# Quantization cut into six pieces between the gate/up products, and a third buffer in the output projection

## What was changed

The helper that quantizes a tile is split: it now returns its six pieces, and the old name calls them all. The gate/up loop emits one piece behind each of the six products; the waits for the earlier transposes and store move to the head of the loop. In the output projection the residual tile `xres` and the sum `ra` get three buffers in place of two, with a semaphore for each; PSUM stays at two.

```diff
-        dXR = [Sem(nc, es, "dXRa"), Sem(nc, es, "dXRb")]
-        dXS = [Sem(nc, es, "dXSa"), Sem(nc, es, "dXSb")]
+        dXR = [Sem(nc, es, "dXRa"), Sem(nc, es, "dXRb"), Sem(nc, es, "dXRc")]
+        dXS = [Sem(nc, es, "dXSa"), Sem(nc, es, "dXSb"), Sem(nc, es, "dXSc")]
...
-        def emit_quant(src_ap, F, q, out_ap):
+        def quant_stages(src_ap, F, q, out_ap):
...
-            front(0)
-            front(1)
-            mid(0)
-            mid(1)
-            back(0)
-            back(1)
+            return [lambda: front(0), lambda: front(1), lambda: mid(0),
+                    lambda: mid(1), lambda: back(0), lambda: back(1)]
+
+        def emit_quant(src_ap, F, q, out_ap):
+            for st in quant_stages(src_ap, F, q, out_ap):
+                st()
...
-                 nc.sbuf_tensor("xres", [128, 2 * D], F32) as xres, \
-                 nc.sbuf_tensor("ra", [128, 2 * D], F32) as ra, \
+                 nc.sbuf_tensor("xres", [128, 3 * D], F32) as xres, \
+                 nc.sbuf_tensor("ra", [128, 3 * D], F32) as ra, \
...
                 def p3_head(tt):
+                    s3 = tt % 3
                     g = tt % 2
                     b = 8 * g
-                    if add_done[g]:
-                        p.wait("sync", sV, add_done[g])
-                    p.do("sync", lambda e, tt=tt, g=g: e.dma_start(
-                        out=xre[:, g, :], in_=x_rt[:, tt, :]), dXR[g], 16)
-                    dS_here = dXR[g].n
-                    if add_done[g]:
-                        p.wait("tensor", sV, add_done[g])
+                    if tt >= 3:
+                        p.wait("sync", sV, add_vals[tt - 3])
+                    p.do("sync", lambda e, tt=tt, s3=s3: e.dma_start(
+                        out=xre[:, s3, :], in_=x_rt[:, tt, :]), dXR[s3], 16)
+                    dS_here = dXR[s3].n
+                    if tt >= 2:
+                        p.wait("tensor", sV, add_vals[tt - 2])
...
-                    p.wait("vector", dXR[g], dS_here)
-                    if store_done[g]:
-                        p.wait("vector", dXS[g], store_done[g])
-                    p.do("vector", lambda e, g=g: e.tensor_tensor(
-                        out=raa[:, g, :], in0=psy[:, g, :], in1=xre[:, g, :], op=ALU.add), sV, 1)
+                    p.wait("vector", dXR[s3], dS_here)
+                    if tt >= 3:
+                        p.wait("vector", dXS[s3], store_vals[tt - 3])
+                    p.do("vector", lambda e, g=g, s3=s3: e.tensor_tensor(
+                        out=raa[:, s3, :], in0=psy[:, g, :], in1=xre[:, s3, :], op=ALU.add), sV, 1)
...
                     for tt in range(NTT + 1):
+                        qst = None
+                        if tt >= 1:
+                            tp_ = tt - 1
+                            par = tp_ % 2
+                            p.wait("vector", dHS[par])
+                            p.wait("vector", tH[par])
+                            qst = quant_stages(
+                                hbuf.ap()[:, par * I_FF:(par + 1) * I_FF], I_FF, qb,
+                                hq.ap()[:, par * I_FF:(par + 1) * I_FF])
...
                                 sV_sg[g] = sV.n
+                                if qst is not None:
+                                    qst[ci]()
                         if tt >= 1:
+                            if tt == NTT:
+                                for st in qst:
+                                    st()
                             tp = tt - 1
                             par = tp % 2
-                            p.wait("vector", dHS[par])
-                            p.wait("vector", tH[par])
-                            emit_quant(hbuf.ap()[:, par * I_FF:(par + 1) * I_FF], I_FF, qb,
-                                       hq.ap()[:, par * I_FF:(par + 1) * I_FF])
```

More of the change, by code:

```diff
@@ L513, in build_program @@
                 p.wait("sync", sV, sV_attn)
-                add_done = {0: 0, 1: 0}
-                store_done = {0: 0, 1: 0}
-                sq_done = {0: 0, 1: 0}
+                add_vals = {}
+                store_vals = {}
+                sq_vals = {}
                 def p3_head(tt):
+                    s3 = tt % 3
                     g = tt % 2
                     b = 8 * g
-                    if add_done[g]:
-                        p.wait("sync", sV, add_done[g])
-                    p.do("sync", lambda e, tt=tt, g=g: e.dma_start(
-                        out=xre[:, g, :], in_=x_rt[:, tt, :]), dXR[g], 16)
-                    dS_here = dXR[g].n
-                    if add_done[g]:
-                        p.wait("tensor", sV, add_done[g])
+                    if tt >= 3:
[5 more added lines that the diff above has]
+                        p.wait("tensor", sV, add_vals[tt - 2])
                     for i in range(NCT):
@@ L540, in p3_head @@
                     p.wait("vector", sT, sT.n)
-                    p.wait("vector", dXR[g], dS_here)
-                    if store_done[g]:
-                        p.wait("vector", dXS[g], store_done[g])
-                    p.do("vector", lambda e, g=g: e.tensor_tensor(
-                        out=raa[:, g, :], in0=psy[:, g, :], in1=xre[:, g, :], op=ALU.add), sV, 1)
-                    add_done[g] = sV.n
-                    p.chain("vector", lambda e, g=g, b=b: e.tensor_reduce(
-                        out=small[:, b:b + 1], in_=raa[:, g, :], axis=AX.X, op=ALU.add), sV)
+                    p.wait("vector", dXR[s3], dS_here)
[3 more added lines that the diff above has]
+                        out=raa[:, s3, :], in0=psy[:, g, :], in1=xre[:, s3, :], op=ALU.add), sV, 1)
+                    add_vals[tt] = sV.n
+                    p.chain("vector", lambda e, s3=s3, b=b: e.tensor_reduce(
+                        out=small[:, b:b + 1], in_=raa[:, s3, :], axis=AX.X, op=ALU.add), sV)
                     p.wait("scalar", sV, sV.n)
-                    p.chain("scalar", lambda e, g=g, b=b: e.activation(
-                        out=sqsc[:, :], in_=raa[:, g, :], func=AF.Square,
+                    p.chain("scalar", lambda e, s3=s3, b=b: e.activation(
+                        out=sqsc[:, :], in_=raa[:, s3, :], func=AF.Square,
                         accum_out=small[:, b + 1:b + 2]), sA)
-                    sq_done[g] = sA.n
+                    sq_vals[tt] = sA.n
                 def p3_tail(tt):
+                    s3 = tt % 3
                     g = tt % 2
                     b = 8 * g
-                    p.wait("vector", sA, sq_done[g])
+                    p.wait("vector", sA, sq_vals[tt])
                     p.chain("vector", lambda e, b=b: e.tensor_scalar(
@@ L581, in p3_tail @@
                         scale=small.ap()[:, b + 3:b + 4]), sA)
-                    p.chain("scalar", lambda e, g=g, b=b: e.activation(
-                        out=raa[:, g, :], in_=raa[:, g, :], func=AF.Identity,
+                    p.chain("scalar", lambda e, s3=s3, b=b: e.activation(
+                        out=raa[:, s3, :], in_=raa[:, s3, :], func=AF.Identity,
                         scale=small.ap()[:, b + 6:b + 7], bias=small.ap()[:, b + 7:b + 8]), sA)
                     p.wait("scalar", sA, sA.n)
-                    p.do("scalar", lambda e, tt=tt, g=g: e.dma_start(
-                        out=x1_rt[:, tt, :], in_=raa[:, g, :]), dXS[g], 16)
-                    store_done[g] = dXS[g].n
+                    p.do("scalar", lambda e, tt=tt, s3=s3: e.dma_start(
+                        out=x1_rt[:, tt, :], in_=raa[:, s3, :]), dXS[s3], 16)
+                    store_vals[tt] = dXS[s3].n
                 p3_head(0)
@@ L595, in build_program @@
                 if debug:
-                    p.wait("gpsimd", dXS[0])
-                    p.wait("gpsimd", dXS[1])
+                    for s_ in dXS:
+                        p.wait("gpsimd", s_)
                     p.do("gpsimd", lambda e: e.dma_start(
@@ L619, in build_program @@
                 x1qa = x1q.ap().rearrange("p (q t d) -> p q t d", q=2, d=D)
-                for g in range(2):
-                    p.wait("sync", dXS[g])
-                    p.wait("scalar", dXS[g])
+                for s_ in dXS:
+                    p.wait("sync", s_)
+                    p.wait("scalar", s_)
                 ps_tp4 = nc.psum_tensor("ps_tp4", [128, 2048], BF16)
```

## The computation

```python
def fp4_quant_dequant(x):
    xb = x.reshape(shape[:-1] + (shape[-1] // BLOCK, BLOCK))      # BLOCK = 16
    scale = jnp.max(jnp.abs(xb), axis=-1, keepdims=True) / 6.0
    scale = jnp.maximum(scale, jnp.float32(1e-12))
    xn = xb / scale
    idx = jnp.searchsorted(_MID, jnp.abs(xn))
    q = _GRID[idx] * jnp.sign(xn) * scale
    return q.reshape(shape)
def fp4_linear(x, w):
    return jnp.einsum('bsk,nk->bsn', fp4_quant_dequant(x), fp4_quant_dequant(w))

x = L0_attn_x                                    # (8, 2048, 1024), float32
x = _layernorm(x + attention(x))                 # 16 heads, decay exp(-alpha*lag) on the scores
gate = fp4_linear(x, w_gate)                     # w_gate, w_up: (2816, 1024)
y = fp4_linear(x, w_up)
h = jax.nn.silu(gate) * y
x = _layernorm(x + fp4_linear(h, w_down))        # w_down: (1024, 2816)
```

## Where the time went without the edit

| | before |
|---|---|
| median time | 3435.6 us (3434.16 to 3437.04, 2 runs) |
| profiled execution | 3432.29 us |
| its span, slowest core | 3430.7 us |
| VectorE busy | 2193.6 us (64%) |
| TensorE busy | 1425.0 us (42%) |
| ScalarE busy | 973.4 us (28%) |
| gate/up stage, matmuls and products | from about 2458 to 3131 us |
| output projection and norm | from about 1225 to 1376 us |

### Its profile

One profiled execution on the slowest core, in us unless ns is written; L12 is line 12 of the kernel. 1 busy time (PEld: TensorE's weight loads), 2 busy tenths in 40 slices (PEclk: granted clock), 3 DMA queues, 4 the chain that ended last, 5 costly groups with the idle time before them and its releaser, 6 DMA issues.

```text
span 3430.7 us, 25238 instructions; the slowest of 8 cores (3421.5 to 3430.7 us)
## 1 busy us (share of the span) xinstructions
PE 1425.0 (42%) x7186; PEld 539.7 (16%) x7186; DVE 2193.6 (64%) x2968; ACT 973.4 (28%) x844; POOL 23.7 (1%) x37
## 2 busy tenths in 40 slices
PE   5776555555555555010000000000444454441298
PEld 3331111111111121000000000000212222220143
DVE  2006777777777623787997888888567666667323
ACT  1224555555555523111111111111111221111022
POOL 0000000000000000000000000000000000000000
PEclk9997888888888877555555555555677777776599
DMA  4110000000000042111221111111001111111344
GB/s 74 25 25 0 1 1 1 1 1 1 1 1 1 1 109 104 57 37 46 76 76 54 37 37 37 40 46 37 1 19 33 34 34 27 31 33 32 97 175 158
DMA packets 88473, 136.95 MB, mean 40 GB/s; under 512 B 59154, under 2 KB 59154, under 8 KB 87314
## 3 DMA queue, kind: packets, MB, share of 16 engines
q1 hardware_dynamic: 73986, 88.66, 8.4%
q0 software_dynamic: 9744, 29.89, 3.7%
q10 hardware_dynamic: 4608, 16.78, 1.2%
HBM read 102.25 MB, written 34.08 MB: 40 GB/s over the span
## 4 chain that ended last, share of the span: by engine, by line
DVE 49%; PE 24%; ACT 11%; issue 8%; DMA 6%; DVEq 1%; SPq 1%; ACTq 0%; POOL 0%; POOLq 0%
DVE SDr L449 9%; ACT PT L461 8%; PE ps_o L838 4%; DVE qc L187 4%; DVE qc L177 4%; DVE qxn L157 4%; DVE qr L150 4%; PE ps_g L733 4%; PE ps_q L327 3%; PE ps_u L739 3%; DVE qc L159 2%; DVE qc L184 2%; DVE qm L172 2%; DVE qm L182 2%; DVE qc L165 2%
## 5 line engine op out<-in xcount | busy, mean ns | idle before, releaser
L449 DVE TENSOR_TENSOR SDr<-ps_s,Wd 128x512 f32<-128x512 f32 x1024 | 639.8, 683 | 312.0 <-PE ps_s L423 221.8
L461 ACT ACTIVATE PT<-SDr 128x2048 bf16<-128x2048 f32 x256 | 474.9, 1902 | 402.2 <-DVE SDr L449 402.2
L163 ACT ACTIVATE qcc<-qc 128x1024 bf16<-128x1024 bf16 (+1 forms) x108 | 129.5, 1199 | 1022.2 <-DVE qc L159 1022.2
L215 PE MATMUL ps_tp<-idn,wqo 128*128 128x128 bf16 x352 | 52.6, 291 | 797.5 <-DVE wqo L188 776.1
L733 PE MATMUL ps_g<-wgT,x1qT 128*128 128x512 bf16 (+1 forms) x768 | 191.5, 398 | 341.5 <-DVE hbuf L752 340.9
L397 PE MATMUL ps_av<-PT,VV 128*64 128x512 bf16 x1024 | 235.9, 453 | 222.5 <-DVE QT L484 222.5
L423 PE MATMUL ps_s<-QT,KT 64*128 64x512 bf16 x1024 | 221.9, 421 | 156.9 <-DVE SDr L449 151.9
L404 PE MATMUL ps_d<-PT,ones 128*64 128x512 bf16 x1024 | 226.6, 434 | 0.0
L752 DVE TENSOR_TENSOR hbuf<-sg,ps_u 128x512 f32<-128x512 f32 x96 | 60.4, 641 | 207.6 <-ACT sg L746 207.6
L739 PE MATMUL ps_u<-wuT,x1qT 128*128 128x512 bf16 (+1 forms) x768 | 174.7, 372 | 0.0
L187 DVE COPY_PREDICATED qc<-qm,qc 128x1024 bf16<-128x1024 int8 (+1 forms) x108 | 151.8, 1406 | 11.1
(11 more groups left out here) (95 smaller groups left out, 1942.3 us busy)
## 6 DMA issues: line engine op xcount, KB each, us to landing
wst<-wd SPq DMA_DIRECT2D x8, 1408.0 KB
wst<-wg SPq DMA_DIRECT2D x11, 1024.0 KB
wst<-wu SPq DMA_DIRECT2D x11, 1024.0 KB
hqT_scr<-hqT POOLq DMA_DIRECT2D x16, 704.0 KB, 3.4
hin<-hqT_scr SPq DMA_DIRECT2D x16, 704.0 KB
xres<-x SPq DMA_DIRECT2D x16, 512.0 KB, 3.7
x_scr<-ra ACTq DMA_DIRECT2D x16, 512.0 KB, 2.6
x1sl<-x_scr SPq DMA_DIRECT2D x8, 1024.0 KB
```

What stands on the lines that cost most here:

```text
L449: return e.tensor_tensor(out=SDr.ap()[:, s8 * 512:(s8 + 1) * 512], in0=ps.ap()[:, b2 * 512:b2 * 512 + QC], in1=wd_ap, op=ALU.mult)
L461: e.activation(out=PT.ap()[:, 4 * g * QC:(4 * g + 4) * QC], in_=SDr.ap()[:, r8 * 2048:(r8 + 1) * 2048], func=AF.Exp), sA, 1)
```

## A guess before measuring

Each stage was costed by its own limit: VectorE's pace in gate/up, TensorE in the output projection once the store's wait goes. 3435.6 - 126 - 40 = 3270 us, range 3225 to 3330.

## On the chip

New time over old: 0.9481, so faster.

The changed kernel takes 3269.5 us (median of 12 runs, 3243.6 to 3286.0) against 3436.9 us (median of 10 runs) for the kernel before: 167.4 us less, a ratio of 0.9481 with a 95% interval of 0.9443 to 0.9519. The ratio is formed from the fast runs alone (two of the 12, at 3281.2 and 3286.0 us, count as slow, with one die over 1% behind the other), so it is not the quotient of the two medians, 0.951. The kernel is faster, and half a microsecond from the 3270 us of the forecast.

A forecast was written before the change was run, and what follows sets the result against it.

The forecast's parts named there:

- The main cause, hidden matmuls in gate/up: Gate/up stage: TensorE's chunks run under VectorE's quantization, a tile falls from 45.4 to 37 us, 126 us saved.
- The cost that comes back, ScalarE's order: Gate/up: ScalarE's square ahead of the next silu costs VectorE 1.2 us twice and 0.45 us twice, 3.3 us a tile.
- The sum for gate/up: Gate/up: 32.9 plus 3.3 gives 36.2 us a tile, taken as 37; 15 x (45.4 - 37) = 126 us saved.
- The rival, a lost clock: Gate/up: short bursts lose TensorE's fast clock, tile 42 us; without projection gain 3385 us; chance 0.04 for within 2%.
- The projection: Output projection: a third buffer takes the store out of the loop, removing TensorE's wait for the add, 40 us saved.
- The total: Whole kernel: 3435.6 us less 126 us in gate/up and 40 us in the output projection, 3270 us.
- the other stages stay: Stages outside gate/up and the output projection: no change in time.

## Afterwards

### Why the prediction was right

**The main cause, hidden matmuls in gate/up: right.** The prediction said that VectorE sat idle before the products because TensorE, only two chunks ahead, stood still under the quantization, and that a piece of the quantization behind each product would run over the chunks. With that part of the change alone the kernel took 3294.7 us against 3437.9 us, 143.2 us less, of the 167.4 us that the whole change gave. A tile went from 45.4 to 36.2 us with VectorE's busy time unchanged (2193.6 and 2195.6 us). On core 2 VectorE's idle time before the products fell from 208.2 to 67.4 us, 140.8 us, and the stage became 138.4 us shorter. With the old order kept and TensorE merely given four PSUM buffers in place of two, gate/up was 95.4 us shorter at a granted clock of 0.77, so what counts is that TensorE need not stop while VectorE quantizes. The Trainium skill says, in Perfetto Trace Analysis, section Optimization Strategy, that stretches with different contended engines may gain from being interleaved, and that a gap that keeps returning on the engine that should be full can mean too little SBUF or PSUM for the next tile. The trace agrees with both: VectorE, the fuller engine of the stage (430 of 640 us), was idle for about 12.5 us in every tile, behind a TensorE that stood 24.32 us for want of a PSUM buffer, and both cures worked.

**The cost that comes back, ScalarE's order: right in kind and nearly in size.** The prediction expected the square ahead of the silu to cost VectorE 1.2 us twice and 0.45 us twice a tile, 3.3 us. The trace has 1.11 and 0.38 us, 44.8 us in all on core 0 (43.7 on core 2), 3.0 us a tile. With the silu put ahead of the squares the wait was 1.7 us in all on core 2 and gate/up took 628.2 us in place of 667.0.

**The sum for gate/up: 12 us too small.** I rounded the tile from 36.2 up to 37 us for TensorE's uneven clock and got 126 us. The tile was 36.2 us and 15 x (45.4 - 36.2) = 138 us; measured on core 2, 138.4 us. The clock needed no allowance: VectorE sets the pace, and TensorE waited 186.6 us for it in the stage (core 2).

**The rival, a lost clock: it did not happen.** It had TensorE at its slow level in short bursts, a tile of 42 us and a kernel of 3385 us. The granted clock in the stage rose from 0.73 to 0.88 of full speed. Before, TensorE stood for 24.32 us and then took 3.57 us for 8 matmuls, about 0.45 us each, which is the 1.2 GHz level; after, a wait of 0.66 us left 8 matmuls at 1.89 us, the 2.4 GHz level, while one of 4.76 us was followed by 3.22 us. The Trainium skill, in TensorE: Matmul & The Clock Gate, section HAM oscillation — how this bites in real kernels, tells of a kernel whose long waits between bursts of matmuls made each burst start throttled. By it, fewer long waits mean a better clock, and the trace agrees: 0.73 with a wait of 24.32 us in each tile, 0.88 with none above about 5 us. The length of the last wait alone does not settle it, though: a wait of 2.17 us was followed by 8 matmuls in 3.52 us.

**The projection: right in kind, 40 us forecast and 53 found.** The prediction let the third buffer take TensorE's wait for the add, 39.5 us, and nothing else. The first to last add went from 130.6 to 77.0 us on core 0. TensorE's wait for the add gave 39.5 - 8.7 = 30.8 us, since the store was not wholly out of the loop: the add still waited 21.1 us for it, where it had waited 75.0. TensorE's matmuls gave another 79.0 - 63.4 = 15.6 us, at a granted clock of the stage that rose from 0.77 to 0.87 as the waits went. The end gave 7.5 us: the last add started 11.5 us behind TensorE's last matmuls (1352.85 to 1364.39) and now 4.0 us (1302.63 to 1306.64). Together 53.9 us, against 53.6 from the first to the last add. So the wait was taken 9 us too large, and two terms stood at nothing: the matmuls, which I held at their old speed, and the end. It is the sum's buffer that does it: with a third buffer for the sum and still two for the residual tile the stage took 76.2 us on core 2, and 76.7 us where both got a third.

**The total: right by two errors that cancel, which is luck.** The two stages gave 138.4 + 53.2 = 191.6 us on core 2, 25.6 more than my 166, which would be about 3245 us. The fastest runs bear this out: 3243.6 us against 3431.2 us for the kernel before, 187.6 us less. But 8 of the 12 runs took over 3265 us, and so the median is 3269.5 us; in each of them some cores took longer at a lower granted clock. The kernel before has such runs too (of the 7 beside the experiments three took 3458.0 to 3474.7 us, with a granted clock of 0.692 to 0.697 on most of the late cores against 0.703 on most others), but only 3 of its 10 runs here took over 3450 us, so its median has nothing of it. Where the changed kernel's profiled run (3275.0 us) lost its time is seen: mostly in a stage that the change does not touch. Its cores 6 and 7 began their attention at 296.1 and 294.8 us, the others by 276.2 us. Up to there the same matmuls kept TensorE busy for 219.5 us on core 6 at a granted clock of 0.86, and for 199.4 us on core 0 at 0.94. I had said that the other stages stay, and they do in what they execute; the lower clock was no term of the sum. The same delay stood on two cores of the run with the pieces alone (286.6 and 293.2 us) and on two of the run with the third sum buffer alone (297.2 and 300.1 us), so neither part by itself is needed for it. What lowers the clock, and whether the change makes it more frequent, stays open.

### What to carry to other kernels

When the limiting engine idles for chunks of another and that other stands still for want of a buffer while the first works on something else, cut that work into pieces and put a chunk's consumption between them; count the gain as idle time before the consumers, less what the new order costs on the engines in between. More buffers without a new order gave about two thirds of it here. After interleaving, look at each in-order engine in the chain: a short instruction (the silu, 0.60 us) queued behind a longer one (the square, 1.38 us) cost 3.0 us a tile, and with the silu moved ahead the stage was 38.8 us shorter. And compare stages on one core that ran at its usual clock: the medians of the whole kernels told 167 us where the stages and the fastest runs told 188 to 192.

### What the runs showed of the hardware

- With the waits of TensorE its slow clock went too, so a removed wait paid twice. In the projection 256 matmuls of the same shape took 79.0 us at a granted clock of 0.77 and 63.4 us at 0.87.
- The length of one wait does not tell the clock behind it. In the first line 8 matmuls behind a wait of 2.17 us run at the slow level (changed kernel, core 6); in the other two, 8 matmuls behind waits of 3.55 us take 1.89 us, the fast level, and 2.30 us, partly slow (with the silu ahead of the squares, core 2).

```profile
2560.61 3.52 PE L744 MATMUL ps_g<-wgT,x1qT 128*128 128x512 bf16 x8 [2.17 <-DVE hbuf L763]
...
2658.14 1.89 PE L747 MATMUL ps_g<-wgT,x1qT 128*128 128x512 bf16 x8 [3.55 <-DVE hbuf L774]
...
2665.31 2.30 PE L747 MATMUL ps_g<-wgT,x1qT 128*128 128x512 bf16 x8 [3.55 <-DVE hbuf L774]
```

- The DMA transposes of a tile, issued one behind another from one queue, come next as a limit: 22 of them, between the end of its quantization (2564.30 + 1.63 us, core 6 of the changed kernel) and the issue of its store at 2595.76 us, took 29.8 us, 1.35 us each. With the silu ahead of the squares the tile came down to 33.6 us, and VectorE met the store behind them for the first time.

```profile
2564.30 1.63 DVE L188 TENSOR_TENSOR hq<-qc,qs 128x1408 bf16<-128x1408 bf16 x1
...
2595.76 0.53 POOL L784 DMA_DIRECT2D hqT_scr<-hqT  x1 [35.16 <-DMA hqT<-hq]
```

- Stages of equal code differ by core and by run, in pairs of cores. In the run with the silu ahead of the squares cores 4 and 5 took 196.4 and 193.6 us for the last stage, at a granted clock of 0.80 on core 4, and core 2 took 164.1 us at 0.97. Cores 6 and 7, on the same die as 4 and 5, took 163.6 and 163.7 us. In the Q, K and V projection the late pairs were cores 6 and 7 (changed kernel, and third sum buffer alone) and cores 2 and 3 (pieces alone), with the other pair of the die at attention by 276.8 us.
